# Stack rows and shift row placed five SBUF partitions apart

**Trace summary.** The page is one execution under the profiler, slowest core; times in us unless marked ns, Lnnn a source line. Parts: engine busy times, 40 slices in busy tenths (PEclk is TensorE's granted clock), DMA queues, the critical chain, the costliest instruction groups (busy, mean ns, idle before and its releaser), DMA issues.

```text
span 1127.5 us, 23752 instructions
## 1 busy us (share of the span) xinstructions
PE 861.2 (76%) x8106; PEld 667.4 (59%) x8107; DVE 522.0 (46%) x2114; ACT 551.0 (49%) x744; POOL 508.7 (45%) x647
## 2 busy tenths in 40 slices
PE   3089697978979789797970667786898898996980
PEld 1056566666756566565650335555787886985870
DVE  5172654627354363644523011113756757576440
ACT  1266464646647366564630242223656666475440
POOL 7040333626234263433343778865545645453222
PEclk9599898999989899898985798887899998998895
DMA  2705034160611607043100454555133333132113
GB/s 47 96 1 72 12 77 35 30 82 2 93 18 59 53 1 105 7 86 26 31 12 18 100 93 80 83 105 126 51 94 97 99 95 91 23 107 77 41 12 91
DMA packets 91135, 68.50 MB, mean 61 GB/s; under 512 B 42892, under 2 KB 83274, under 8 KB 89098
## 3 DMA queue, kind: packets, MB, share of 16 engines
q1 hardware_dynamic: 74154, 55.36, 25.0%
q0 software_dynamic: 16832, 11.09, 6.9%
HBM read 46.86 MB, written 21.37 MB: 61 GB/s over the span
## 4 chain that ended last, share of the span: by engine, by line
PE 35%; DMA 18%; POOL 16%; issue 12%; DVE 7%; ACT 5%; SPq 3%; POOLq 0%; DVEq 0%; another core or an unknown queue 0%; ACTq 0%
DMA stack<-zeros 10%; PE pv L1614 9%; PE ring L1587 6%; POOL acc_d L728 6%; PE pv L1427 3%; DMA acc_d<-stack,srec 3%; DVE masked L1030 2%; DMA hl_d<-lo 2%; PE ring L1349 2%; POOL stack L718 2%; PE ring L1369 2%; ACT Pb L827 2%; PE ring L1458 2%; PE ring L1438 1%; ACT Pb L843 1%
## 5 line engine op out<-in xcount | busy, mean ns | idle before, releaser
L1030 DVE CUSTOM_DVE_ANT_0 masked<-ring,mask_max 128x192 bf16<-128x192 f32 (+1 forms) x512 | 142.0, 337 | 120.1 <-PE ring L1349 115.7
L728 POOL DMA_INDIRECT acc_d<-stack,srec x84 | 134.9, 1606 | 111.9 <-DVE stack L1217 75.8
L1228 DVE SCALAR_TENSOR_TENSOR stack<-stack 128x512 f32<-128x512 f32 x240 | 156.8, 689 | 41.0 <-ACT stack L904 29.4
L904 ACT ACTIVATE stack<-ring,kprm 128x512 f32<-128x512 f32 x160 | 110.9, 795 | 96.3 <-DVE stack L1228 95.5
L669 POOL TENSOR_SCALAR_AFFINE_SELECT Pb<-Pb 128x1024 f32<-128x1024 f32 x64 | 68.8, 1092 | 197.4 <-ACT Pb L827 121.5
L1614 PE MATMUL pv<-stack 128*128 128x128 f32 x1120 | 134.6, 282 | 15.3 <-issue 8.1
L1614 PEld LDWEIGHTS pv<-stack 128*128 128x128 f32 x1120 | 131.3, 197 | 19.3 <-issue 10.7
L1587 PE MATMUL ring<-stack 128*128 128x256 f32 x560 | 133.9, 403 | 2.8 <-DVE stack L1228 2.0
L833 ACT ACTIVATE Pb<-ring 128x768 f32<-128x768 f32 x128 | 101.3, 812 | 59.7 <-PE ring L1378 59.2
L1587 PEld LDWEIGHTS ring<-stack 128*128 128x128 f32 x560 | 112.9, 203 | 25.9 <-DVE stack L1228 5.1
L1349 PE MATMUL ring<-stack 128*128 128x192 f16 (+1 forms) x512 | 66.8, 260 | 77.2 <-DMA stack<-zeros 37.0
(11 more groups left out here) (204 smaller groups left out, 1282.8 us busy)
## 6 DMA issues: line engine op xcount, KB each, us to landing
stack<-L_ffn_kan_sl_W SPq DMA_DIRECT2D x20, 1024.0 KB, 5.1
stack<-hl_d SPq DMA_DIRECT2D x24, 256.0 KB
Pb<-L_ffn_mlp_W SPq DMA_DIRECT2D x22, 256.0 KB
stack<-hl_d SPq DMA_DIRECT2D x24, 128.0 KB
hl_d<-hi SPq DMA_DIRECT2D x7, 384.0 KB, 3.1
hl_d<-lo SPq DMA_DIRECT2D x7, 384.0 KB, 3.7
xb<-L_attn_x SPq DMA_DIRECT2D x9, 256.0 KB
acc_d<-res SPq DMA_DIRECT2D x8, 256.0 KB, 2.7
```

What stands on the lines that cost most here:

```text
L728: pool.indirect_dma_start(acc_d, bass.IndirectOffsetOnAxis(ap=srec[:, kind, u, q, 0:1], axis=0), src[:, u % 2, q, :], None, compute_op=ALU ...
L904: act.activation(sig[z][:, g % SIGS, :], src, ACT.Sigmoid, bias=bias, scale=scale).then_inc(k_sig[z], 1)
L1030: red = dve.tensor_tensor_reduce(masked[:, (NT * n + c) % SLOTS, hh, k0:WQ], slot(job)[:, hh // 2, WQ * (hh % 2) + k0:WQ * (hh % 2 + 1)], ...
L1228: dve.scalar_tensor_tensor(basis[z][:, g % G, :], s_, -1.0, s_, ALU.add, ALU.mult).then_inc(k_bas[z], 1)
```

**Starting point.**

| | before |
|---|---|
| median of 3 runs | 1131.2 us (1121.27 to 1132.82) |
| time of the profiled execution | 1129.22 us |
| its span | 1127.5 us |
| mean granted TensorE clock | 0.893 |
| PE busy | 861.2 us (76%) |
| DVE busy | 522.0 us (46%) |
| ACT busy | 551.0 us (49%) |
| POOL busy | 508.7 us (45%) |
| chain that ended last, share "DMA stack<-zeros" | 10% |

**Reference program.**

```python
h = rmsnorm(x, norm_w)
q = (h @ Wq).reshape(B, T, 16, 8)
k = (h @ Wk).reshape(B, T, 16, 8)
v = (h @ Wv).reshape(B, T, 16, 8)
q_phi, k_phi = taylor_feature_map(q @ Wqf), taylor_feature_map(k @ Wkf)
lin = linear_attention_causal(q_phi, k_phi, v)
win = sliding_window_attention(q, k, v)          # softmax over the last 65 keys
out = jnp.concatenate([lin, win], axis=-1) @ Wout
return x + out
```

**Modification.** The row numbers of the stacks are multiplied by five: row r of the 24 goes to partition 5r, and the shift row from partition 24 to partition 120. Sources, bytes, the number of issues and all matmuls stay as they are.

```diff
 KR = 3 * DH
-SHIFT_ROW = KR
+SPREAD = 5
+SHIFT_ROW = SPREAD * KR
...
+            def stack_rows(first, n):
+
+                return slice(SPREAD * first, SPREAD * (first + n - 1) + 1, SPREAD)
+
             def load_stack(u, s):
 
                 both = 0 if s != 1 else DH
                 hi_again = 2 * DH if s != 1 else 0
-                sp.dma_start(stack[u][s][both:both + 2 * DH, :], hl_d[s].rearrange("a (d h) t -> (a d) (h t)", d=DH)
+                sp.dma_start(stack[u][s][stack_rows(both, 2 * DH), :], hl_d[s].rearrange("a (d h) t -> (a d) (h t)", d=DH)
                              ).then_inc(stack_loaded[u], 16)
-                sp.dma_start(stack[u][s][hi_again:hi_again + DH, :], hl_d[s, 0].rearrange("(d h) t -> d (h t)", d=DH)
+                sp.dma_start(stack[u][s][stack_rows(hi_again, DH), :], hl_d[s, 0].rearrange("(d h) t -> d (h t)", d=DH)
                              ).then_inc(stack_loaded[u], 16)
```

**Forecast.** Between batches the kernel was taken as bound by the load of the next stacks, slowed by crowding into neighbouring partitions. Waits 37, start 4 and clock 2 sum to 43 us off 1131: 1088 us, 8 times in 10 between 1072 and 1106.

**Outcome.** The edit saved 5.0% of the run time.

The kernel after the change took 1071.25 us (median of 10 runs, 1064.55 to 1080.23), the kernel before 1129.0 us (10 runs, 1121.27 to 1135.3). The ratio is 0.9495, with a 95% interval from 0.9458 to 0.9532: 57.75 us less by the medians, 57.0 us by the ratio.

What follows compares the result with a forecast made beforehand.

Steps and rivals of the forecast that it cites:

- The rate of the spread load: Load of the next stacks between batches: at half to a third of the packet time, 7 to 10 us instead of 16.97 us.
- The rival: Load of the stacks: 16 KB rows read from DRAM slow the packets; load stays 17 us, time 1131 us (within 1%: 0.06).
- What crowds: Load of the stacks: many engines write through few SBUF entrances; partitions 0 to 15 reach four of 16 ports, step five eleven.
- The wait, 37 us: Between batches: TensorE's idle time on the load, 5.3 us for each of seven, goes whole with a load under 11 us.
- The clock, 2 us: After the idle stretch between batches: clock granted at 0.82, 1.00 before it; without the gap 2 us come back.
- The start, 4 us: Kernel start: TensorE waits until the row of ones has landed behind the first load; an estimated 4 us come back.
- the prediction's nothing: Experts' part: untouched by the change, so no gain or loss was counted there.

**Why the prediction had the cause right and the gain too small.**

The prediction was 43 us off 1131 us, 37 us of waits in front of the batches, 4 us at the start and 2 us of clock, with 59 us as the most that its range allowed. Measured was 57.75 us off 1129.0 us. So 1071.25 us lies outside the range by less than 1 us, and it does so only because the kernel before came out 2 us faster over ten runs than over three. The real miss is the gain, which is a third larger than 43 us.

**The main cause.** The 24 rows of 16 KB of each stack were written into neighbouring partitions, and packets into neighbours crowd each other. A packet took 2.74 us on the mean and takes 0.96 us five partitions apart; a load took 16.5 us from the first packet to the last and takes 6.65 us, with the same source, bytes and issues. That took 12.1 us from the start of the kernel and 47.4 us from the attention in the profiled executions, 59.5 us together; the medians differ by 57.75 us. With only one of the two sets of stacks spread, the attention was 7.0 us shorter for each load that was spread, and for none of the others.

**The rate of the spread load.** The prediction put it at 7 to 10 us, from GB/s and DMA share of two stretches before (80 and 250 GB/s at full share). Its own factor, half to a third of 16.97 us, gives 5.7 to 8.5 us. Measured were 6.65 us from the first to the last packet, against 16.5 us before, a little below the range it wrote. The rate came out as it read it: 126 GB/s at a DMA share of 0.49 in the kernel after, some 257 GB/s at full share. The rival, that packets were slow because of the 16 KB rows read from DRAM, is refuted by the change itself: sources are unchanged, packets are a third as long.

**What crowds.** It is not the distance alone. Rows four apart loaded in 6.0 us and five apart in 6.65 us; two apart took 9.1 us and three apart 9.4 us. (Step n below is rows n partitions apart; a port is one of the entrances through which transfers write into SBUF.) The Trainium skill, "SBUF — State Buffer", section "Door 1: The DMA port swizzle", gives four neighbouring partitions and the four that lie 32 above them one of 16 ports. By that map the busiest port gets four of 16 rows at step 1, three at step 3 and two at steps 2, 4 and 5, and the loads of 8 rows four, two, two, one and two at steps 1 to 5. The traces agree with the order this gives for steps 4, 2, 3 and 1. The page's asymptote of 27.2 GB/s for one port also fits the shortest packet of the kernel after: 16 KB in 608 ns, 26.9 GB/s; no run here tells whether the port or the one DMA engine that moves a packet sets that pace. Steps 2 and 5 have the same counts and yet 9.1 and 6.65 us; that by the map eleven ports are reached by 16 rows at step 5 and eight at step 2 may be the reason, but no run isolates it. The number of ports reached does not explain everything either: by the map the 24 rows of a stack reach ten at step 3 and eight at step 2, and step 3 was not faster. That the partitions written decide is shown; the exact rule is not.

**The wait, 37 us.** The idle time in front of the score matmuls, 5.3 us for each of seven batches, was taken to go as a whole, since the load (7 to 10 us) would end before TensorE had finished the batch before. It did: no wait on a load is left, and TensorE's idle time in the attention fell by 34.7 us, 2.3 us less than the term. For the longest of the seven waits, 7.7 of 16.9 us, the load had to take under 9.3 us and not under 11, as the prediction has it; it did.

**The clock, 2 us.** This is the step that failed. The prediction read the clock of 0.82 behind the idle stretch and gave it 2 us for all batches together. That stretch says more: TensorE was busy in it for 7.75 us at 0.82, so 0.18 x 7.75 = 1.4 us were lost behind one wait, an estimate of 10 us for seven. The idle time was counted seven times, the clock about once. Measured were 12.7 us. The trace of the kernel before has the granted clock around one wait, in stretches of 3 us (busy time by engine, PEclk, DMA share, GB/s):

```profile
109.00:112.00 3.00, 1.70 (x48) 1.10 (x40) 0.69 (x1) 0.60 (x1) 0.00 (x0) 1.00 0.96 77
112.00:115.00 3.00, 0.00 (x0) 0.00 (x0) 0.00 (x0) 0.00 (x0) 0.00 (x0) 0.93 0.59 61
115.00:118.00 3.00, 0.00 (x0) 0.00 (x0) 0.00 (x0) 0.00 (x0) 0.00 (x0) 0.50 0.38 46
118.00:121.00 3.00, 2.63 (x23) 2.55 (x24) 1.27 (x11) 1.02 (x1) 0.00 (x0) 0.50 0.00 1
121.00:124.00 3.00, 2.55 (x23) 1.92 (x21) 2.88 (x20) 1.65 (x2) 2.18 (x2) 0.93 0.02 5
```

After the engine had stood idle the clock fell to 0.50 (1.2 GHz), and it was still 0.50 in the first 3 us of the new batch: 23 matmuls in 2.63 us. Around the waits of the other six batches the granted clock, in stretches of 20 us, was 0.74 to 0.91. The same matmuls of the attention took 418.5 us before and 405.9 us after, 12.7 us less, 1.8 us for each change of batch. Filling the waits with idle matmuls while the loads stayed slow gave about 10 us of that busy time back in the attention (the whole kernel became slower by 1.2%; its profiled execution lost the time in a part that was not touched). With this term right the sum would have been 37 + 4 + 12.7 = 54 us, 1077 us, and with the start right too 62 us, 1069 us.

**The start, 4 us.** Also mis-sized: 12.1 us. The prediction saw that TensorE waits there for the row of ones "behind the first load" and put an estimate on its landing. It overlooked two issues of 10.71 us in all on SyncE in front of that row: the queue was held up by the slow load. The row is that of batch 1's stacks, which batch 0 does not need; the load of batch 0 itself was over at 45.0 us, 10.8 us before the first score matmul. In the kernel after, the same row is issued at 37.20 us, right behind the clearing of those stacks on ScalarE (to 37.16 us), so a still faster load could not bring its issue forward. With the loads of batches 0, 2, 4 and 6 put back to neighbouring partitions the first score matmul came at 56.7 us again, and the two issues took 11.28 us; with those of the other batches put back it came at 43.4 us, and they took 1.43 us.

**What was given back.** Against 59.5 us the medians show 57.75 us. The experts' part took 579.3 us before; with rows two, three or four apart it took 576.7 to 584.6 us, and 588.8 us in the profiled execution after. It has no part in the change, and the differences go roughly with the granted clock (0.85 to 0.87). With one trace of each kernel a loss of a few us there can't be told from none; the prediction's nothing fits.

**What to carry to other kernels.**

Where a load into few partitions has a high DMA share at few GB/s, compare the two numbers with a stretch that writes many partitions: if packets are slow for their bytes, spread the rows over SBUF, and try more than one step, since the widest was not the fastest here (6.0 us at four, 6.65 us at five); zero rows of a 128-row contraction are free places for it. Once a load ends before the engine wants it, a still better step gains nothing that these runs show (6.0 and 6.65 us: 0.9477 and 0.9495). And price a wait of TensorE with what follows it, as many times as it occurs: here 5 us of idle time cost 7 us, the rest being matmuls at half clock.

**What had not been expected of the hardware.**

- The issues became dearer: with strided partitions SyncE took 0.51 us instead of 0.31 us for an issue of 16 rows and about 0.65 us instead of 0.33 us for one of 8 rows, 4.2 us instead of 2.7 us for a batch's seven. Here that was hidden.
- A slow load held up the issuing engine itself: two small issues behind it took 10.71 us (11.28 us with only the other set spread), against 1.33 us behind the fast load (1.43 us with only this set spread).
- Keeping TensorE busy with useless matmuls raised the granted clock of that part (0.94 to 0.98) and still left the kernel 1.2% slower; the loss lay in the experts' part behind it (591.9 against 579.3 us in the profiled executions). The cause is open.
